# Causal attention: scores of two row groups issued alternately into two banks, and every other copy of the transposed probabilities on ScalarE

## Chip, cores and metric

The kernel runs on one core of a Trainium2 chip. The metric is the time of one execution on the device in microseconds (us). Three runs of the kernel before took 1093.84 us in the median (1093.32 to 1095.11).

## What is computed

A block of two layers over x (16 sequences of 128 rows, 256 wide): cross attention with 16 heads, a mixture of 8 experts, a causal attention with 16 heads of width 16, and a gated network with weights and activations rounded to FP8. Each adds to x. The change lies in the third part, cut here to what matters (q is the normalised x, latent_kv the context):

```
qp = q @ Wq.T
k, v = split(latent_kv @ Wkv_expand.T)
scores = einsum('bhqd,bhkd->bhqk', qh, kh) / sqrt(16)
scores = where(causal, scores, lowest)
attn = softmax(scores)
out = einsum('bhqk,bhkd->bhqd', attn, vh)
x = x + out.reshape(b, sq, 256) @ Wout.T
```

## The kernel before

Every engine runs an order written out by hand, and semaphores tie the engines together. There are four stages with a barrier after each of the first three; the third (lines 713 to 839 on TensorE, 1089 to 1151 on ScalarE, 1471 to 1575 on VectorE) is the causal attention.

Its unit of work is a row group: one sequence and 4 of its 16 heads. Four row groups (w = 0 to 3) make a sequence, 64 make the stage. Queries and keys of row group w lie in the 32 partitions from 32w on, so one score matmul contracts over 32 rows. A pipeline of 16 iterations a group, in a hardware loop with a part ahead and a part behind it, takes up one row group in each iteration i. Lags say which one a step works on:

- `project` (L715): in iterations 0, 1, 2 of each 8, queries and keys of two sequences into bank 6; ScalarE copies them out (`project`, L1092).
- `scores3` (L733), lag 4: a matmul of the mask with the identity opens bank w (L742), then 4 matmuls add the scores of 4 heads (L748). In 32-bit float each is 2 records in the trace, so a row group has 8. It waits for the exponentials of the row group that used the bank before.
- `row_max3` (L1476), VectorE, lag 4: the row maxima of the bank, negated. `exps3` (L1103), ScalarE, lag 4: 4 exponentials into prob3.
- `transpose3` (L752), lag 6: 4 transposes (L761) of the probabilities into bank 4, which is single: it waits for the copy of the row group before.
- `probs_out3` (L1487), lag 6: VectorE copies bank 4 to one of two halves of probT3 (L1495).
- `mix3` (L764), lag 8: probabilities times values, 4 matmuls in column strips of 32 (L776, 8 records). For w = 0 it waits for `mixed_out` (L1116) of the sequence before, ScalarE's copy of bank 5 after its last mix.
- Once a sequence, in iterations 0, 1 and 2 of each 4: `turn_back` (L790) and `normalise3` (L1505, L1508); `project_out` with two transposes (L819) and then two matmuls (L826); `add3` (L1522). `quantise_x` (L1534) spreads the next layer norm and the rounding over four iterations of VectorE (L1549 to L1565).
- Only in the first 11 iterations: `turn_weights` (L803, L809), `weights_hi` and `weights_lo`, which turn the weights of the last stage through bank 7 with the same three engines.

The order within an iteration is, on TensorE: project, scores, turned weights, mix, turn back, transposes, project out. On ScalarE:

```
project(g, i)
exps3(g, i)
mixed_out(g, i)
weights_hi(g, i)
ctx_out3(g, i)
```

and on VectorE:

```
row_max3(g, i)
weights_lo(g, i)
normalise3(g, i)
probs_out3(g, i)
add3(g, i)
quantise_x(g, i)
```

In the first stage `scores` (L527) does the like with 64 rows: its innermost loop goes over two heads, whose rows are partitions 0 to 63 and 64 to 127 and whose results go to banks 2 and 3 (L539).

Of the kernel before, what the change touches and what calls it, by code (L numbers as in the profile page):

```python
# [32 lines left out]
DC = D // P  # L33
# [28 lines left out]
def build(nc, a, out):  # L62
    with ExitStack() as ctx:
        def sb(name, shape, dt=F32):
            return ctx.enter_context(nc.sbuf_tensor(name, shape, dt))

        def sem(name):
            return ctx.enter_context(nc.semaphore(name))
# [8 lines left out]
        identb = sb("identb", [P, P], BF16)  # L77
        mask = sb("mask", [P, 4, P], BF16)
# [52 lines left out]
        def carve(region, at, parts, shape, dt=F32):  # L131
            n = int(np.prod(shape))
            if dt == BF16:
                v = region[0:parts, at:at + (n + 1) // 2].bitcast(BF16)
                v = v[:, 0:n]
            else:
                v = region[0:parts, at:at + n]
            names = "abcd"[:len(shape)]
            if len(shape) > 1:
                v = v.rearrange(f"p ({' '.join(names)}) -> p {' '.join(names)}",  # L140
                                **{k: s for k, s in zip(names[1:], shape[1:])})
            return v
# [51 lines left out]
        probT3 = carve(raw, 11520, P, [2, 4, P])  # L194
# [33 lines left out]
        def bank(i):  # L228
            return ps[:, i, :]

        def bank16(i):
# [39 lines left out]
        s3_mm, s3_max, s3_exp, t3_mm, t3_out = (sem("s3_mm"), sem("s3_max"), sem("s3_exp"), sem("t3_mm"),  # L271
                                                sem("t3_out"))
        o3_mm, o3_r, o3_out, u3_mm, u3_out, y3_mm, y3_add = (sem("o3_mm"), sem("o3_r"), sem("o3_out"),
                                                             sem("u3_mm"), sem("u3_out"), sem("y3_mm"),
                                                             sem("y3_add"))
# [17 lines left out]
        def wait(eng, s, v):  # L293

            if isinstance(v, int) and v <= 0:
                return
            eng.wait_ge(s, v)
# [21 lines left out]
        def stage(g, i, lag, steps, groups=NG):  # L319

            if isinstance(g, int):
                f = g * steps + i - lag
                if f < 0 or f >= groups * steps:
                    return None
                return f // steps, f % steps
            back = -((i - lag) // steps)
            return g - back, (i - lag) % steps
# [17 lines left out]
        STEPS3, NG3 = 16, 4  # L345
        S3, T3, O3, R3, U3, Y3 = 4, 6, 8, 9, 10, 11
# [99 lines left out]
        def _(pe):  # L446
            mm = nc.tensor.matmul
# [9 lines left out]
            for n, (kind, m) in enumerate(PREP):  # L457
# [4 lines left out]
                if kind == "x":  # L462
                    pe.wait_ge(xn_ready, GB * (m + 1))
                    for k in range(GB):
                        for c in range(DC):
                            last = nc.tensor.transpose(to[:, c, k * P:(k + 1) * P],
                                                       xn_all[:, (GB * m + k) % (NB // 2), c * P:(c + 1) * P],
                                                       ident[:])
                elif kind == "wc":
                    pe.wait_ge(ld_w if m < H0 // 2 else ld_wb, 32)  # L470
                    for c in range(DC):
                        last = mm(to[:, c, :], r_wq[:, m, c * P:(c + 1) * P], r_wkcq[:, m, :])
                elif kind == "qk":
                    pe.wait_ge(ld_w2, 16 * len(WEIGHTS2))
                    for k in range(4):
                        h = 8 * (m // 2) + m % 2 + 2 * k
                        r = slice(64 * (h % 2), 64 * (h % 2) + 64)
                        for half in range(2):
                            last = mm(to[:, k, half, :], r_wqrT[r, h // 2, half * HALF:(half + 1) * HALF],
                                      r_wkrT[r, h // 2, :])  # L480
                elif kind == "vo":
                    for k in range(2):
                        for odd in range(2):
                            h = 4 * m + 2 * k + odd
                            last = mm(to[64 * odd:64 * odd + 64, k, :], r_wkckv[:, h, :], r_woT[:, h, :])
                else:
                    pe.wait_ge(kv_ready, 2)
                    for k in range(4):
                        last = nc.tensor.transpose(to[:, k * P:(k + 1) * P],
                                                   kvd[:, 4 * m + k].rearrange("p a d -> p (a d)"), ident[:])  # L490
# [241 lines left out]

            def scores3(g, i):  # L733
                s = stage(g, i, S3, STEPS3, NG3)
                if s is None:
                    return
                grp, k = s
                f, half, b, w = STEPS3 * grp + k, 2 * grp + k // 8, k // 4 % 2, k % 4
                if k % 8 == 0:
                    pe.wait_ge(pj_out, 3 * half + 3)  # L740
                wait(pe, s3_exp, f - 3)
                mm(bank(w), identb[:], mask[:].rearrange("p k l -> p (k l)"), start=True, stop=False)  # L742
                r = slice(32 * w, 32 * w + 32)
                t = slice(b * P, (b + 1) * P)
                for ct in range(DC):
                    for e in range(2):
                        o = 2 * ct + e
                        last = mm(bank(w)[:, o * P:(o + 1) * P], q3[r, k // 8, e, ct, t], k3[r, k // 8, ct, t],  # L748
                                  start=False, stop=(o == 3))
                last.then_inc(s3_mm, 1)  # L750

            def transpose3(g, i):  # L752
                s = stage(g, i, T3, STEPS3, NG3)
# [76 lines left out]
            def body3(g, i):  # L830
                project(g, i)
                scores3(g, i)
                turn_weights(g, i)
                mix3(g, i)
                turn_back(g, i)
                transpose3(g, i)
                project_out(g, i)
# [79 lines left out]
        def _(act):  # L917
            def copy(o, i):
                return nc.scalar.activation(o, i, ACT.Copy)  # L919
# [172 lines left out]
            def project(g, i):  # L1092
                s = stage(g, i, 0, STEPS3, NG3)
                if s is None or i % 8 > 2:
                    return
                grp, u = s[0], i % 8
                half = 2 * grp + i // 8
                act.wait_ge(pj_mm, 3 * half + u + 1)
                wait(act, s3_mm, 8 * (half - 1))
                dst = k3[:, i // 8] if u == 2 else q3[:, i // 8, u]  # L1100
                copy(dst.rearrange("p c t -> p (c t)"), bank(6)).then_inc(pj_out, 1)

            def exps3(g, i):  # L1103
                s = stage(g, i, S3, STEPS3, NG3)
                if s is None:
                    return
                grp, k = s
                f = STEPS3 * grp + k
                act.wait_ge(s3_max, f + 1)
                wait(act, t3_mm, f - 3)  # L1110
                for o in range(4):
                    last = nc.scalar.activation(prob3[:, k % 4, o, :], bank(k % 4)[:, o * P:(o + 1) * P],  # L1112
                                                ACT.Exp, bias=nmax3[:, k % 4, o:o + 1])
                last.then_inc(s3_exp, 1)

            def mixed_out(g, i):  # L1116
                s = stage(g, i, O3, STEPS3, NG3)
                if s is None or s[1] % 4 != 3:
                    return
                b = 4 * s[0] + s[1] // 4  # L1120
                act.wait_ge(o3_mm, 4 * (b + 1))
                wait(act, r3_mm, b)
                copy(mixed.rearrange("p w t -> p (w t)"), bank(5)).then_inc(m3_out, 1)

            def weights_hi(g, i):
                if not isinstance(g, int) or g > 0 or i >= W_TURNS:
                    return
                act.wait_ge(w4_mm, i + 1)
                hi, _, src = turned(i)
                if i == W_TURNS - 1:  # L1130
                    copy(hi, src)
                    hi, _, src = last_turn
                copy(hi, src).then_inc(w4_hi, 1)

            def ctx_out3(g, i):
                s = stage(g, i, U3, STEPS3, NG3)
                if s is None or s[1] % 4 != 3:
                    return
                b = 4 * s[0] + s[1] // 4
                act.wait_ge(u3_mm, b + 1)  # L1140
                wait(act, y3_mm, b)
                copy(ctx3T.rearrange("p c t -> p (c t)"), bank(7)[:, 0:D]).then_inc(u3_out, 1)

            def body3(g, i):
                project(g, i)
                exps3(g, i)
                mixed_out(g, i)
                weights_hi(g, i)
                ctx_out3(g, i)
# [59 lines left out]
        def _(dve):  # L1209
            V = nc.vector  # L1210
# [11 lines left out]
            for b in range(NB):  # L1222
                last = V.bn_aggr(mv[:, b, :], st6[:, b, :])
# [107 lines left out]
            for j in range(2):  # L1331
                last = V.memset(wgu_n[LAST_ROWS:P, NF * j + NF - 1, :], 1.0)
# [153 lines left out]

            def probs_out3(g, i):  # L1487
                s = stage(g, i, T3, STEPS3, NG3)
                if s is None:
                    return  # L1490
                grp, k = s
                f = STEPS3 * grp + k
                dve.wait_ge(t3_mm, f + 1)
                wait(dve, o3_mm, f - 1)
                V.tensor_copy(probT3[:, k % 2].rearrange("p o t -> p (o t)"), bank(4)).then_inc(t3_out, 1)  # L1495

            def normalise3(g, i):
                s = stage(g, i, R3, STEPS3, NG3)
# [397 lines left out]
```

## Time and profile before

| | |
|---|---|
| median of 3 runs | 1093.84 us |
| lowest, highest | 1093.32, 1095.11 us |
| profiled execution, its own time from first to last instruction (the span) | 1091.5 us |
| TensorE (PE) busy, of it | 1006.2 us |
| VectorE (DVE) | 712.1 us |
| ScalarE (ACT) | 453.7 us |
| GpSimd (POOL) | 395.2 us |
| mean granted TensorE clock | 0.943 of full |

Busy time is the time in which an engine executes an instruction. The profile's page also cuts the span into 40 slices and gives each engine's share in tenths and the granted clock; the trace behind it gives each instruction's start and duration, and what it waited for. A record of a matmul lasts longer than its distance to the next one, since they are pipelined, so the cost of a matmul is read from start to start.

### The profile page before, as it was taken

How to read it: one execution, taken by the hardware profiler on the slowest of the kernel's cores; microseconds unless marked ns; L12 is line 12 of the kernel's file. 1: busy time of each engine (PE TensorE's matmuls, PEld its weight loads, DVE VectorE, ACT ScalarE, POOL GpSimd, SP SyncE). 2: the span in 40 equal slices, each digit the busy share in tenths (PEclk: the TensorE clock that was granted, in tenths of full speed). 3: DMA queues.
4: the chain of work that ended last, by engine and by line, in shares of the span. 5: the costliest groups of instructions: out<-in, count | busy, mean ns of one | idle time of the engine just before them, and what ended most of it. 6: DMA issues, size and time to landing. Idle time of an engine off the chain costs nothing.

```text
span 1091.5 us, 21391 instructions
## 1 busy us (share of the span) xinstructions
PE 1006.2 (92%) x7492; PEld 840.4 (77%) x7492; DVE 712.1 (65%) x1438; ACT 453.7 (42%) x1365; POOL 395.2 (36%) x446
## 2 busy tenths in 40 slices
PE   3999999999999999977878999987999999987997
PEld 3888888888888888866767888875777777765885
DVE  5577676767676767647996334342357777787984
ACT  2544343434343434344413443433334544443552
POOL 3165454545454545427734342530000000101331
PEclk9999999999999999997888999996579999998997
DMA  9210000000000000002020000000000000000000
GB/s 376 90 81 2 1 1 0 0 0 0 0 0 0 0 0 0 0 1 70 13 53 1 1 0 0 0 0 1 1 1 2 1 0 0 0 1 1 20 19 39
DMA packets 5384, 21.14 MB, mean 19 GB/s; under 512 B 1848, under 2 KB 2112, under 8 KB 4384
## 3 DMA queue, kind: packets, MB, share of 16 engines
q1 hardware_dynamic: 4224, 18.51, 4.5%
q0 software_dynamic: 544, 1.44, 0.5%
q10 hardware_dynamic: 576, 0.66, 0.2%
q8 instruction: 24, 0.39, 0.2%
q14 instruction: 16, 0.13, 0.0%
HBM read 18.51 MB, written 2.10 MB: 19 GB/s over the span
## 4 chain that ended last, share of the span: by engine, by line
PE 60%; issue 16%; DVE 12%; POOL 5%; ACT 4%; DMA 1%; ACTq 0%; POOLq 0%; DVEq 0%
PE ps L452 7%; PE ps L748 6%; PE ps L454 5%; PE ps L453 5%; PE ps L587 5%; POOL hT_lo L1767 4%; PE ps L522 4%; PE ps L539 3%; PE ps L761 3%; PE ps L568 2%; PE ps L776 2%; DVE arena L1258 2%; PE ps L553 2%; PE ps L826 1%; PE ps L742 1%
## 5 line engine op out<-in xcount | busy, mean ns | idle before, releaser
L1686 POOL TENSOR_TENSOR arena<-arena 96x256 f32<-96x256 f32 x256 | 208.9, 835 | 214.7 <-DVE arena L1258 214.6
L943 ACT ACTIVATE arena<-ps,arena 128x128 f32<-128x128 f32 x256 | 90.4, 365 | 198.6 <-DVE arena L1268 190.8
L1257 DVE TENSOR_TENSOR arena<-ps,rope_c 96x512 f32<-96x512 f32 x128 | 87.8, 686 | 128.3 <-PE ps L454 128.2
L452 PE MATMUL ps<-xn_lo,wc_hi 128*96 (+1 forms) x512 | 154.1, 301 | 1.0 <-ACTq L316 0.9
L919 ACT ACTIVATE arena<-ps 128x256 f32<-128x256 f32 (+2 forms) x260 | 110.0, 479 | 106.1 <-PE ps L553 44.7
L454 PE MATMUL ps<-xn_hi,wc_hi 128*96 (+1 forms) x512 | 143.4, 280 | 0.0
L453 PE MATMUL ps<-xn_hi,wc_lo 128*96 (+1 forms) x512 | 143.0, 279 | 0.0
L1767 POOL TENSOR_TENSOR hT_lo<-arena,hT_hi 128x512 fp32r<-128x512 f32 x64 | 83.7, 1330 | 111.4 <-ACT hT_hi L1054 111.3
L1112 ACT ACTIVATE late<-ps,arena 128x128 f32<-128x128 f32 x256 | 73.0, 368 | 103.9 <-DVE arena L1484 103.9
L452 PEld LDWEIGHTS ps<-xn_lo,wc_hi 128*96 128x96 f32 x512 | 82.3, 161 | 29.0 <-issue 18.5
L1384 DVE SCALAR_TENSOR_TENSOR x<-ps,arena,x 128x256 f32 (+1 forms) x128 | 53.1, 477 | 73.1 <-PE ps L454 73.0
L1053 ACT ACTIVATE arena<-ps,arena 128x512 f32<-128x512 f32 x64 | 44.0, 688 | 119.2 <-PE ps L454 118.2
L1258 DVE TENSOR_TENSOR arena<-ps,rope_s 96x512 f32<-96x512 f32 x128 | 86.6, 677 | 0.0
L452 PE MATMUL ps<-fc_lo,hT_hi 128*128 128x256 f32 x256 | 74.6, 291 | 10.6 <-POOL hT_lo L1767 8.5
L748 PEld LDWEIGHTS ps<-arena 32*128 32x128 f32 x512 | 67.0, 200 | 21.8 <-issue 21.8
L453 PEld LDWEIGHTS ps<-xn_hi,wc_lo 128*96 128x96 f32 x512 | 82.7, 162 | 0.4
L454 PEld LDWEIGHTS ps<-xn_hi,wc_hi 128*96 128x96 f32 x512 | 82.8, 162 | 0.0
L748 PE MATMUL ps<-arena 32*128 32x128 f32 x512 | 79.9, 299 | 0.0
L1282 DVE TENSOR_TENSOR arena<-arena 128x512 f32<-128x512 f32 x64 | 77.5, 1210 | 2.2
L454 PE MATMUL ps<-fc_hi,hT_hi 128*128 128x256 f32 x256 | 73.8, 288 | 0.0
L453 PE MATMUL ps<-fc_hi,hT_lo 128*128 128x256 f32 x256 | 73.8, 288 | 0.0
L522 PE MATMUL ps<-arena,wqk 96*64 96x256 f32 x512 | 69.4, 386 | 0.0
(206 smaller groups left out, 2244.1 us busy)
## 6 DMA issues: line engine op xcount, KB each, us to landing
arena<-in_L_ffn_fc_w SPq DMA_DIRECT2D x2, 2048.0 KB, 9.9
x<-in_x SPq DMA_DIRECT2D x2, 1024.0 KB, 7.5
arena<-in_L_xattn_Wq SPq DMA_DIRECT2D x2, 1024.0 KB, 12.5
arena<-in_L_xattn_Wo SPq DMA_DIRECT2D x1, 2048.0 KB, 22.9
out_x<-x SPq DMA_DIRECT2D x4, 512.0 KB, 2.6
arena<-in_L_xattn_w_kc_q SPq DMA_DIRECT2D x2, 768.0 KB, 14.0
arena<-in_L_xattn_W_qr SPq DMA_DIRECT2D x1, 768.0 KB, 17.0
arena<-in_L_ffn_w_down SPq DMA_DIRECT2D x1, 704.0 KB, 4.0
```

What stands on the lines that cost most here:

```text
L452: mm(o, w_hi, m_lo, start=start, stop=False)
L453: mm(o, w_lo, m_hi, start=False, stop=False)
L454: return mm(o, w_hi, m_hi, start=False, stop=stop)
L522: last = mm(bank(BB)[64 * h:64 * h + 64, 0:GT], wqk[:, 2 * p + h, half, :], roped[:, p % 2, h, half * GT:(half + 1) * GT], start=(half == ...
L748: last = mm(bank(w)[:, o * P:(o + 1) * P], q3[r, k // 8, e, ct, t], k3[r, k // 8, ct, t], start=False, stop=(o == 3))
L919: return nc.scalar.activation(o, i, ACT.Copy)
L943: last = nc.scalar.activation(prob[:, p % 4, k, :], bank(SB + k // 2)[:, (k % 2) * P:(k % 2 + 1) * P], ACT.Exp, bias=nmax[:, p % 2, k:k + ...
L1257: V.tensor_tensor(t1[:, h, :], q, rc, ALU.mult)
L1258: V.tensor_tensor(t2[:, h, :], q, rs, ALU.mult).then_inc(q_scaled, 1)
L1282: V.tensor_tensor(prob[:, p % 4], prob[:, p % 4], rinv[:, p % 2, :].unsqueeze(2).to_broadcast([P, 4, P]), ALU.mult).then_inc(p_norm, 1)
L1686: last = G.tensor_tensor(roped[:, p % 2, h, lo:lo + GT], t1[:, h, lo:lo + GT], t2[:, h, other:other + GT], ALU.add)
L1767: G.tensor_tensor(hT_lo[:, e % 2, m, :], hT[:, m, :], hT_hi[:, e % 2, m, :].bitcast(F32), ALU.subtract).then_inc(h_lo, 1)
```

## The change

```diff
             def scores3(g, i):
                 s = stage(g, i, S3, STEPS3, NG3)
-                if s is None:
+                if s is None or s[1] % 2:
                     return
                 grp, k = s
-                f, half, b, w = STEPS3 * grp + k, 2 * grp + k // 8, k // 4 % 2, k % 4
+                f, half, b, w0 = STEPS3 * grp + k, 2 * grp + k // 8, k // 4 % 2, k % 4
                 if k % 8 == 0:
                     pe.wait_ge(pj_out, 3 * half + 3)
-                wait(pe, s3_exp, f - 3)
-                mm(bank(w), identb[:], mask[:].rearrange("p k l -> p (k l)"), start=True, stop=False)
-                r = slice(32 * w, 32 * w + 32)
+                wait(pe, s3_exp, f - 2)
                 t = slice(b * P, (b + 1) * P)
-                for ct in range(DC):
-                    for e in range(2):
-                        o = 2 * ct + e
+                for w in (w0, w0 + 1):
+                    mm(bank(w), identb[:], mask[:].rearrange("p k l -> p (k l)"), start=True, stop=False)
+                for o in range(4):
+                    ct, e = o // 2, o % 2
+                    for w in (w0, w0 + 1):
+                        r = slice(32 * w, 32 * w + 32)
                         last = mm(bank(w)[:, o * P:(o + 1) * P], q3[r, k // 8, e, ct, t], k3[r, k // 8, ct, t],
                                   start=False, stop=(o == 3))
-                last.then_inc(s3_mm, 1)
+                        if o == 3:
+                            last.then_inc(s3_mm, 1)
...
+            def probs_out3(g, i):
+                s = stage(g, i, T3, STEPS3, NG3)
+                if s is None or s[1] % 2 == 0:
+                    return
+                f = STEPS3 * s[0] + s[1]
+                act.wait_ge(t3_mm, f + 1)
+                wait(act, o3_mm, f - 1)
+                copy(probT3[:, 1].rearrange("p o t -> p (o t)"), bank(4)).then_inc(t3_out, 1)
+
...
                 exps3(g, i)
+                probs_out3(g, i)
                 mixed_out(g, i)
...
             def probs_out3(g, i):
                 s = stage(g, i, T3, STEPS3, NG3)
-                if s is None:
-                    return
-                grp, k = s
-                f = STEPS3 * grp + k
+                if s is None or s[1] % 2:
+                    return
+                f = STEPS3 * s[0] + s[1]
                 dve.wait_ge(t3_mm, f + 1)
                 wait(dve, o3_mm, f - 1)
-                V.tensor_copy(probT3[:, k % 2].rearrange("p o t -> p (o t)"), bank(4)).then_inc(t3_out, 1)
+                V.tensor_copy(probT3[:, 0].rearrange("p o t -> p (o t)"), bank(4)).then_inc(t3_out, 1)
```

Even iterations issue the scores of two row groups, odd ones none. The copies of even row groups stay on VectorE, those of odd ones go to ScalarE, behind the iteration's exponentials. The sum is the same.

TensorE, in the loop of the stage, iterations 10 and 11 (L826 belongs to the sequence's output projection). Before:

```order
L742 MATMUL ps<-mask,identb 128x512 [waits s3_exp]
L748 MATMUL ps<-arena 128x128 x4
L776 MATMUL ps<-arena,late 32x128 [waits t3_out]
L776 MATMUL ps<-arena,late 32x128 x3
L758 REGISTER_ALU
L761 MATMUL ps<-ident,late 128x128 [waits t3_out,s3_exp]
L761 MATMUL ps<-ident,late 128x128 x3
L826 MATMUL ps<-arena 128x256 [waits u3_out]
L826 MATMUL ps<-arena 128x256
L742 MATMUL ps<-mask,identb 128x512 [waits s3_exp]
L748 MATMUL ps<-arena 128x128 x4
L776 MATMUL ps<-arena,late 32x128 [waits t3_out]
```

After the change (mix, transposes and L826 are now L778, L763 and L828):

```order
L744 MATMUL ps<-mask,identb 128x512 [waits s3_exp]
L744 MATMUL ps<-mask,identb 128x512
L749 MATMUL ps<-arena 128x128 x8
L778 MATMUL ps<-arena,late 32x128 [waits t3_out]
L778 MATMUL ps<-arena,late 32x128 x3
L760 REGISTER_ALU
L763 MATMUL ps<-ident,late 128x128 [waits t3_out,s3_exp]
L763 MATMUL ps<-ident,late 128x128 x3
L828 MATMUL ps<-arena 128x256 [waits u3_out]
L828 MATMUL ps<-arena 128x256
L778 MATMUL ps<-arena,late 32x128 [waits t3_out]
L778 MATMUL ps<-arena,late 32x128 x3
```

The second mask and the second row group's scores have moved ahead of the mix and transposes of iteration 10, and nothing is left between L828 and the mix of iteration 11.

ScalarE, in the same iterations (10 and 11) and the beginning of the next. Before:

```order
L1112 ACTIVATE late<-ps,arena 128x128 [waits t3_mm,s3_max]
L1112 ACTIVATE late<-ps,arena 128x128 x3
L1109 REGISTER_ALU
L1112 ACTIVATE late<-ps,arena 128x128 [waits t3_mm,s3_max]
L1112 ACTIVATE late<-ps,arena 128x128 x3
L1121 ISA
L919 ACTIVATE late<-ps 128x512 [waits r3_mm,o3_mm]
```

After the change (exponentials are L1114, copies L921):

```order
L1114 ACTIVATE late<-ps,arena 128x128 [waits t3_mm,s3_max]
L1114 ACTIVATE late<-ps,arena 128x128 x3
L1111 REGISTER_ALU
L1114 ACTIVATE late<-ps,arena 128x128 [waits t3_mm,s3_max]
L1114 ACTIVATE late<-ps,arena 128x128 x3
L921 ACTIVATE arena<-ps 128x512 [waits o3_mm,t3_mm]
L1132 ISA
L921 ACTIVATE late<-ps 128x512 [waits r3_mm,o3_mm]
```

The copy of the odd row group's transposed probabilities (the L921 into arena) has come between the exponentials and the copy of the mixed rows (the L921 into late).

## Rows read from the trace of the kernel before

**Rows 1.** Page, busy time of the engines, and the granted clock in 40 slices

```profile
PE 1006.2 (92%) x7492; PEld 840.4 (77%) x7492; DVE 712.1 (65%) x1438; ACT 453.7 (42%) x1365; POOL 395.2 (36%) x446
...
PEclk9999999999999999997888999996579999998997
```

**Rows 2.** Sums of a stretch: length, busy PE, PEld, DVE, ACT, POOL, clock, DMA

```profile
852.00:880.00 28.00, 27.33 (x238) 20.79 (x239) 21.60 (x56) 13.97 (x44) 3.33 (x9) 1.00 0.00 0
```

**Rows 3.** Timeline (start, busy, engine, line), TensorE: first mix of three sequences

```profile
866.47 0.42 PE L776 MATMUL ps<-arena,late 128*32 128x128 f32 x8
...
880.00 0.43 PE L776 MATMUL ps<-arena,late 128*32 128x128 f32 x8 [0.37 <-ACT late L919]
...
891.91 0.42 PE L776 MATMUL ps<-arena,late 128*32 128x128 f32 x8
```

**Rows 4.** Timeline, TensorE, one iteration and the next mask

```profile
875.92 0.38 PE L742 MATMUL ps<-mask,identb 128*128 128x512 bf16 x1
...
876.23 1.15 PE L748 MATMUL ps<-arena 32*128 32x128 f32 x8
...
877.32 0.42 PE L776 MATMUL ps<-arena,late 128*32 128x128 f32 x8
...
877.67 0.66 PE L761 MATMUL ps<-ident,late 128*128 128x128 f32 x4
...
878.16 0.38 PE L742 MATMUL ps<-mask,identb 128*128 128x512 bf16 x1
```

**Rows 5.** Timeline, TensorE, first stage: alternated scores and what follows

```profile
403.91 0.72 PE L539 MATMUL ps<-arena 64*128 64x128 f32 x8
404.55 0.16 PEld L452 LDWEIGHTS ps<-xn_lo,wc_hi 128*96 128x96 f32 x1
```

**Rows 6.** Timeline, three engines, from L826 to the mix at 880.00

```profile
875.06 1.03 PE L826 MATMUL ps<-arena 128*128 128x256 f32 x4
...
877.16 0.18 DVE L1550 BATCH_NORM_AGGREGATE late<-late 128x2 f32<-128x6 f32 x1
...
877.42 0.69 DVE L1484 TENSOR_REDUCE arena<-ps 128x4 f32<-128x512 f32 x1
...
878.23 1.14 ACT L1112 ACTIVATE late<-ps,arena 128x128 f32<-128x128 f32 x4 [1.97 <-DVE arena L1484]
...
879.24 0.61 ACT L919 ACTIVATE late<-ps 128x512 f32<-128x512 f32 x1
```

**Rows 7.** Timeline, VectorE, after the mix at 880.00

```profile
881.75 0.68 DVE L1495 COPY arena<-ps 128x512 f32<-128x512 f32 x1
...
883.61 0.69 DVE L1484 TENSOR_REDUCE arena<-ps 128x4 f32<-128x512 f32 x1 [0.21 <-DVE late L1559]
```

**Rows 8.** Timeline, TensorE at a granted clock of 0.50

```profile
800.21 0.63 PE L742 MATMUL ps<-mask,identb 128*128 128x512 bf16 x1
...
800.77 2.07 PE L748 MATMUL ps<-arena 32*128 32x128 f32 x8
...
802.77 0.66 PE L776 MATMUL ps<-arena,late 128*32 128x128 f32 x8
...
803.36 1.12 PE L761 MATMUL ps<-ident,late 128*128 128x128 f32 x4
...
804.27 0.63 PE L819 MATMUL ps<-ident,arena 128*128 128x128 f32 x2
```

**Rows 9.** A wait of TensorE (timeline), and sums around falls of the clock

```profile
795.60 0.63 PE L761 MATMUL ps<-ident,late 128*128 128x128 f32 x4 [0.76 <-DVE arena L1495]
...
794.00:797.00 3.00, 2.24 (x23) 1.56 (x22) 2.63 (x5) 0.99 (x5) 0.42 (x1) 0.99 0.00 0
797.00:801.00 4.00, 4.00 (x23) 2.77 (x22) 1.99 (x5) 1.84 (x6) 0.00 (x0) 0.50 0.00 0
...
878.00:882.00 4.00, 3.63 (x32) 2.63 (x31) 3.16 (x9) 2.76 (x9) 0.61 (x2) 1.00 0.00 0
...
974.50:978.00 3.50, 1.91 (x24) 1.38 (x26) 2.75 (x7) 1.85 (x6) 0.73 (x2) 0.98 0.00 0
```

## The prediction

> **What bounds the kernel now.** The page's table of engines comes first: TensorE (PE) is busy for 92% of the span, VectorE for 65%, ScalarE for 42% [rows 1]. The change touches only the third stage (causal attention, about 748 to 988 us), so the sums by stretch come next: from 852 to 880 TensorE works for 27.33 of 28 us at full clock, VectorE for 21.60, ScalarE for 13.97 [rows 2]. The timeline then gives the rhythm. The mix of a sequence's first row group (L776) starts at 866.47, 880.00 and 891.91 [rows 3]: a cycle of 8 iterations lasts 25.44 us, the first part of it (880.00 to 891.91) 11.91 and the second 13.53. TensorE waits only 0.37 us in it, for ScalarE before the mix at 880.00. So this stage is bound by TensorE, with two chains through the other engines close behind. About 162 us run in this rhythm (811 to 973), 6.4 cycles; before that come 16 iterations that also carry the turned weights, mostly at the low clock [rows 1].
>
> **What the alternation removes.** An iteration's scores are now a mask matmul, 0.31 us to the next start (875.92 to 876.23), and 8 records of L748, 1.09 us (876.23 to 877.32) [rows 4]: 1.40 us, so 2.80 for two row groups. After the change there are two masks, then 16 records that alternate between two row groups and two banks. The trace has this pattern in the first stage: L539 alternates two groups of 64 rows into two banks, and its 8 records take 0.64 us (403.91 to 404.55) where 8 of L748 take 1.09 [rows 5]. So a record of the other row group costs next to nothing; 16 alternated ones take what 8 take now, about 1.09. A second mask adds 0.21 (its 512 columns at 2.4 GHz) to the 0.31 of the first; the 0.10 between these two I read as the cost of changing from 128 rows to 32. Without scores between them, the odd iterations go from transposes of 128 columns straight to the mix in strips of 32, a change of shape that I price at the same 0.10. A pair: 0.21 + 0.31 + 1.09 + 0.10 = 1.7 us against 2.80. It saves 1.1 us, 4.3 us a cycle. If TensorE stayed the bound, the 32 pairs would give 35 us.
>
> **What the move to ScalarE costs.** VectorE loses 4 copies of 0.69 us a cycle and ScalarE gains 4 of 0.61; both have the time. The scores' own wait is one row group stricter than before, but the exponentials that it names belong to the pair before the last one issued, and end some 5 us earlier: nothing. What matters is the place of the copy. ScalarE's copy of an odd row group stands behind the exponentials of the iteration, and these wait for a row maximum that VectorE reaches only at the end of its own queue. Two serial chains follow.
>
> Chain one, from the L826 of an iteration to the mix of the next sequence. Before: L826 875.06, VectorE's add and statistics to 877.34, row maximum 877.42, exponentials 878.23, copy of the mixed rows 879.24, mix 880.00 [rows 3, 6]: 4.94 us. After: the maximum need not wait for scores (0.08 less), and the odd copy stands between exponentials and mixed rows. That copy delays the next by its 0.61 less the 0.13 by which ScalarE's instructions overlap, 0.48 [rows 6]. The chain becomes 5.3 us. TensorE's own work there falls from 4.5 to 3.4 us (L826 0.86, change of shape 0.10, mix 0.35, transposes 0.49, masks 0.52, scores 1.09) [rows 4, 6]. So it will stand idle for 1.9 us before that mix.
>
> Chain two, from that mix through the transposes, VectorE's normalisation, copy and quantisation, to the next row maximum: 880.00 to 883.61, 3.61 us [rows 3, 7]. Now ScalarE follows: maximum 0.69, gap 0.12, exponentials 1.01 until the next instruction, the odd copy, and 0.76 from a copy's start to TensorE [rows 6]. Together 6.19 us until the transposes of the following pair may start, since they need the bank that this copy empties. TensorE's own work up to there is 4.5 us (mix and transposes twice, L790's and L819's transposes, masks, scores, one more mix). So it waits 1.7 us: 0.7 before the odd transposes, which need VectorE's copy that starts 1.75 us after the mix (881.75) and takes 0.68, and 1.0 before the next even ones [rows 7].
>
> Sum of a cycle at full clock. First part: 6.19, transposes 0.50, chain one 5.3: 12.0 us (11.91 now). Second part: TensorE's own work from the mix to L826, 8.59 us now (866.47 to 875.06), less 1.1, 7.5 (more than chain two), then 5.3: 12.8 us (13.53 now). Cycle: 24.8 against 25.44. Of the 4.3 us of matmul time only 0.6 comes back; 6.4 cycles give -4 us.
>
> **The clock.** The new waits of 1.9 and 1.7 us are not free. The granted clock was 1.00 (2.4 GHz) over the whole rhythm, where TensorE was busy for 3.63 of the 4 us from 878 and more elsewhere. It was 0.50 (1.2 GHz) from 797, after a stretch in which TensorE was busy for 2.24 of 3.00 us, and it fell again within the stretch from 974.5 (mean 0.98), where TensorE was busy for 1.91 of 3.50 [rows 9]. After the change, the 4 us ahead of the mix hold the two masks, the scores and 1.9 us of nothing: thinner than what preceded the fall at 797. I expect a fall there in nearly every cycle. At the low level a mask takes 0.43 or, before scores, 0.56 us, the score records 2.00 (800.77 to 802.77), the mix 0.59, four transposes 0.91 [rows 8], against 0.21, 0.31, 1.09, 0.35 and 0.49. If the clock is low from 1.4 us after the mix, the odd transposes run from 2.5 to 3.4, L819 to 3.8, the masks to 4.8, the scores to 6.8, the mix to 7.4. The next even transposes start there instead of at 6.19 and last 0.4 longer: +1.6 us a cycle. If it is low from the mix itself, L790's transposes and VectorE's copy are 0.9 us later too: +2.5 us. The ends of this price are 0.2 (a short fall that the wait covers) and 5 (the low clock reaches the projections). I take 2.0, between the two cases, since the loop is denser at low clock than now and should win the clock back. Cycle 26.8, +1.4 us, times 6.4 = +9 us.
>
> The Trainium skill (TensorE: Matmul & The Clock Gate, "Why this matters for your kernels") speaks against such a fall: it asks to avoid idle gaps between bursts of matmuls that are longer than any forecast here, and by that rule the clock would hold and the sum would be 1086. The trace does not bear it out: the longest wait of TensorE there was the 0.76 us before 795.60 [rows 9].
>
> **The first 16 iterations.** They run mostly at half clock already. A pair saves 2 x 2.56 - (0.43 + 0.56 + 2.0 + 0.1) = 2.0 us there where TensorE is the bound [rows 8]. Of the six pairs, the first is bound by the chain over the turned weights (some 3.2 us an iteration), the last three by the chains above. Two or three save: -4 us, between 0 and -8.
>
> **Sum.** -4 and +9 make +5 us. The profiled execution spans 1091.5 us; the median of the runs is 1093.84, 2.3 us more for what lies around the span. I add the 5 to the median: 1099 us. The clean-up of the stage (973 to 988) and the last stage are taken as unchanged.
>
> **Rivals.**
> 1. The clock holds (chance 0.27). For it: the alternated records pack more columns into the time that TensorE works, and 6 of 10 us stay dense. Against: the fall at 797 [rows 9]. Then -4 and -4: 1086 us, faster. It decides where the low clock costs less than the 0.6 us that a cycle gains, with the first iterations' 4 us on top: up to 1.2 us a cycle the kernel is not slower.
> 2. The low clock persists (0.07): it is not won back before the projections, whose time doubles as well. 5 us a cycle: 6.4 x 4.4 - 4, about 1118 us.
> 3. TensorE stays the bound (0.03): the row maxima find VectorE free and the copies come early. -35 us, 1059. Against it: the order of both queues, which is fixed.
> 4. The alternated records do not overlap (0.03): 32 rows into one bank of 128 partitions behave unlike L539's 64. Then a pair saves only a switch, TensorE is not idle, the clock holds: 1092 to 1095 us.
> Left for my forecast: 0.60, with +2 to +15 us for most of it.
>
> **How the numbers follow.** A measurement of this kernel can tell 0.2%, 2.2 us, from no change. Faster by more: 0.25 of rival 1, rival 3, and 0.03 of the forecast (short falls): 0.31. Within: 0.10 of the forecast, rival 4, and the other 0.02 of rival 1: 0.15. Slower: the forecast's other 0.47 and rival 2: 0.54. The range must reach to rival 1 and, above, take in a price of 3.5 us a cycle: 1084 to 1110. The forecast alone would span 1094 to 1110.
>
> **What would show it.** In the new profile the 16 alternated records should end about 1.1 us after their start, in pairs a few ns apart. TensorE should wait for ScalarE's copies before the first mix of a sequence (1.9 us) and before the transposes of the next two iterations (1.7 us together); its busy share in the rhythm should fall from 98% to about 85%. The granted clock should drop to 0.50 once a cycle near that mix. The cycle should last 26.8 us (24.8 if the clock holds). I am wrong if the distance between the first mixes is below 24.5 us, if these waits are absent, or if the clock stays at 1.00 with them there.

## The result, and the profile after

The changed kernel took 1082.97 us in the median of 6 runs (1079.4 to 1090.73); beside it the kernel before took 1093.58 (1092.1 to 1095.11). The ratio is 0.992, with a 95% interval from 0.9894 to 0.9946: faster by 0.8%, where I had forecast slower by 0.5%. The measured 1083 us lies just under the range of 1084 to 1110. A second series gave 1082.0 against 1091.67, ratio 0.9923 (0.9896 to 0.995).

The first profiled execution took 1090.73 us and is the slowest of its series. Its page gives the totals and the granted clock, which answer to [rows 1]:

```profile
span 1088.7 us, 21388 instructions
...
PE 982.5 (90%) x7492; PEld 813.3 (75%) x7492; DVE 695.5 (64%) x1406; ACT 468.6 (43%) x1397; POOL 394.8 (36%) x446
...
PEclk9999999999999999997988999996689988879997
```

Its timeline over the end of one sequence and the start of the next, all engines, shows both chains (L828, L778, L792, L763, L921, L1496, L1114, L1506 are the lines that were L826, L776, L790, L761, L919, L1484, L1112, L1495):

```profile
864.31 1.03 PE L828 MATMUL ps<-arena 128*128 128x256 f32 x4
...
866.12 0.59 PE L744 MATMUL ps<-mask,identb 128*128 128x512 bf16 x2
...
866.60 0.69 DVE L1496 TENSOR_REDUCE arena<-ps 128x4 f32<-128x512 f32 x1
...
866.64 1.16 PE L749 MATMUL ps<-arena 32*128 32x128 f32 x16
...
867.32 1.15 ACT L1114 ACTIVATE late<-ps,arena 128x128 f32<-128x128 f32 x4 [1.81 <-DVE arena L1496]
...
868.34 0.61 ACT L921 ACTIVATE arena<-ps 128x512 f32<-128x512 f32 x1
...
868.82 0.62 ACT L921 ACTIVATE late<-ps 128x512 f32<-128x512 f32 x1
...
869.58 0.43 PE L778 MATMUL ps<-arena,late 128*32 128x128 f32 x8 [1.78 <-ACT late L921]
...
871.33 0.68 DVE L1506 COPY arena<-ps 128x512 f32<-128x512 f32 x1
...
872.16 1.09 PE L763 MATMUL ps<-ident,late 128*128 128x128 f32 x4 [0.71 <-DVE arena L1506]
...
873.20 0.69 DVE L1496 TENSOR_REDUCE arena<-ps 128x4 f32<-128x512 f32 x1 [0.21 <-DVE late L1570]
...
874.01 1.14 ACT L1114 ACTIVATE late<-ps,arena 128x128 f32<-128x128 f32 x4 [3.37 <-DVE arena L1496]
...
874.46 2.08 PE L749 MATMUL ps<-arena 32*128 32x128 f32 x16
```

Sixteen score records are busy for 1.16 us at full clock, as 8 were before [rows 4]. On ScalarE the odd copy (868.34) stands between the exponentials and the copy of the mixed rows (868.82), and TensorE waits 1.78 us for the latter before the mix at 869.58, then 0.71 us for VectorE's copy. From that mix to the row maximum are 3.62 us, as in [rows 3, 7]. At 874.46 the 16 records take 2.08 us: the clock is low, from 871.2 on. (In a cycle without a fall the third wait that I forecast, for ScalarE's odd copy, shows as well; it stands below.)

Sums of the same execution by stretch (length, busy PE, PEld, DVE, ACT, POOL, granted clock) show the fall; they answer to [rows 2, 9]:

```profile
852.00:880.00 28.00, 25.27 (x224) 18.04 (x226) 17.95 (x49) 14.61 (x45) 2.22 (x6) 0.84 0.00 0
...
867.00:870.00 3.00, 1.22 (x25) 0.86 (x22) 1.88 (x4) 2.62 (x8) 0.87 (x2) 1.00 0.00 0
870.00:874.00 4.00, 3.29 (x26) 2.38 (x24) 3.02 (x10) 0.64 (x3) 0.00 (x0) 0.65 0.00 0
874.00:881.50 7.50, 7.50 (x48) 5.22 (x47) 3.78 (x12) 3.05 (x10) 0.21 (x2) 0.50 0.00 0
881.50:884.00 2.50, 2.50 (x27) 2.04 (x27) 1.21 (x3) 2.16 (x7) 0.90 (x2) 1.00 0.00 0
```

TensorE works for 1.22 of 3 us, and then the clock goes from its 2.4 GHz level to 1.2 GHz, and is back only at 881.5, behind 7.5 us in which TensorE had no pause.

So the steps are there; where is the time? The starts of the turn-back transposes (L790, then L792), once a sequence, cut the stage into pieces. In us, from the timelines of three profiled executions:

| piece | before | after, 1st | after, 2nd |
|---|---|---|---|
| span's start to sequence 0's | 798.4 | 794.5 | 795.0 |
| to sequence 1's | 17.5 | 12.4 | 12.4 |
| to sequence 12's, 5.5 cycles | 140.6 | 142.8 | 137.6 |
| to sequence 15's | 28.6 | 33.4 | 32.0 |
| to the end | 106.4 | 105.6 | 103.1 |
| whole span | 1091.5 | 1088.7 | 1080.1 |

The 5.5 cycles, in which the forecast saw the loss, lose 2.3 us in one execution and gain 3.0 in the other. The 16 iterations up to sequence 1 gain 8.6 to 9.1 us in both. The last row is almost all of the last stage, which the change leaves alone; over the profiles of all kernels here it takes 102.9 to 106.4 us, so its 3.3 us in the second execution can't be credited to the change.

### The profile page after: what moved, and what is told of

It is laid out like the page before. It is cut to its first block, busy times and chain, and to the rows that moved or that the text cites. A ratio compares the mean times of both kernels' runs of the same rounds, so it can differ in the third digit from the quotient of the medians.

```text
span 1088.7 us, 21388 instructions
## 1 busy us (share of the span) xinstructions
PE 982.5 (90%) x7492; PEld 813.3 (75%) x7492; DVE 695.5 (64%) x1406; ACT 468.6 (43%) x1397; POOL 394.8 (36%) x446
## 4 chain that ended last, share of the span: by engine, by line
PE 56%; issue 17%; DVE 14%; ACT 6%; POOL 5%; DMA 1%; ACTq 0%; DVEq 0%; POOLq 0%
PE ps L452 7%; PE ps L587 5%; PE ps L454 5%; PE ps L453 5%; POOL hT_lo L1778 4%; PE ps L522 4%; PE ps L539 3%; PE ps L763 3%; PE ps L749 2%; PE ps L568 2%; DVE arena L1270 2%; PE ps L553 2%; PE ps L828 2%; PE ps L904 2%; PE ps L877 1%
## 5 line engine op out<-in xcount | busy, mean ns | idle before, releaser
L921 ACT ACTIVATE arena<-ps 128x256 f32<-128x256 f32 (+2 forms) x292 | 127.7, 496 | 102.5 <-PE ps L553 44.7
L1114 ACT ACTIVATE late<-ps,arena 128x128 f32<-128x128 f32 x256 | 73.2, 368 | 91.7 <-DVE arena L1496 91.4
L1801 POOL TENSOR_TENSOR late<-late,epst 128x1 f32<-128x1 f32 x16 | 3.1, 191 | 182.8 <-DVE late L1561 182.8
L452 PE MATMUL ps<-xn_lo,fc_hi 128*128 (+1 forms) x128 | 55.0, 430 | 12.4 <-DVE fc_lo L1340 9.4
```

What stands on the lines that cost most here:

```text
L452: mm(o, w_hi, m_lo, start=start, stop=False)
```

## Experiments

All were timed beside the kernel before; the last two on another chip, where it took 1092.29 us. "Cycle" is the distance of every other turn-back in the profiled execution.

**The change once more (after_again).** No edit.

> The changed kernel once more. Theory A (the granted clock falls once in some cycles, and its price depends on where in the cycle the fall lands): cycles between 24.7 and 27.6 us again, with another mix of them than in the first profile, and a time anywhere from 1079 to 1091 us. Theory B (the long cycles of 27.5 us are a property of the order of work, not of the clock): the same mix of cycles as in the first profile, and times within 2 us of each other.

Measured: 1082.0 us (1081.18 to 1083.43). Cycles of 24.6 to 24.7 us where the clock held and 24.6 to 25.3 where it fell; none of 27.5. One cycle without a fall, TensorE's rows with a wait, and the first mix of the sequence after it:

```profile
870.07 0.42 PE L778 MATMUL ps<-arena,late 128*32 128x128 f32 x8 [1.78 <-ACT late L921]
...
872.65 0.63 PE L763 MATMUL ps<-ident,late 128*128 128x128 f32 x4 [0.77 <-DVE arena L1506]
...
876.27 0.63 PE L763 MATMUL ps<-ident,late 128*128 128x128 f32 x4 [0.89 <-ACT arena L921]
...
881.99 0.43 PE L778 MATMUL ps<-arena,late 128*32 128x128 f32 x8 [0.33 <-ACT late L921]
```

These are the waits that the prediction put at 1.9, 0.7 and 1.0 us. The sums around the next fall, and of the cycle that holds it:

```profile
893.00:896.00 3.00, 1.27 (x15) 1.10 (x16) 1.51 (x4) 2.69 (x9) 0.03 (x1) 0.96 0.00 0
896.00:899.00 3.00, 2.56 (x17) 1.69 (x17) 2.67 (x10) 0.00 (x0) 0.00 (x0) 0.50 0.00 0
899.00:903.00 4.00, 3.93 (x44) 2.67 (x44) 2.97 (x8) 3.05 (x10) 0.00 (x0) 0.98 0.00 0
882.30:906.90 24.60, 21.86 (x219) 16.04 (x217) 17.30 (x49) 14.12 (x44) 2.22 (x6) 0.93 0.00 0
```

It is the same wait, but the clock is back before 903, and the cycle of 24.6 us is no longer than one without a fall. In the first profile the clock stayed low for 10 us twice (the one shown from 871 to 881) and made cycles of 27.5 us. What differs is where in the cycle the fall starts. The nine falls of the two profiles in the rhythm, counted from the start of the first mix (L778) of the sequence, with the time from that mix to the next sequence's, less the same piece in fill (the next experiment, where the clock held):

| fall starts | clock low for | piece longer by |
|---|---|---|
| 0.33 and 0.16 us before the mix | 3.4 us | 0.9 us |
| 0.35 after | 3.4 | 0.7 |
| 0.75 and 0.83 after | 3.4 | 0.3 and 0.2 |
| 1.03 and 1.16 after | 3.4 | 0.1 |
| 1.34 and 1.62 after | 10.2 | 3.0 and 2.9 |

Theory A holds in its own words: the order of work is the same, and the price depends on where in the cycle the fall lands. Why the late falls last three times as long, these runs don't show.

**The clock held by more work (fill).** Six matmuls whose results nobody reads, inside the wait before the first mix:

```diff
+                if k % 8 == 0:
+                    for _ in range(6):
+                        mm(bank(6), identb[:], mask[:].rearrange("p k l -> p (k l)"), start=True, stop=True)
```

> The whole change, and 6 more matmuls of 512 columns (1.3 us, results never read) after the scores of iterations 4 and 12 of 16, inside the wait of 1.9 us ahead of the first mix. Theory A (the wait makes the clock fall): the clock stays at 1.00 through the rhythm, the cycle is 24.6 to 25.0 us throughout, the time 1076 to 1081 us and closer together than without. Rival (the falls come from elsewhere): falls remain, and the kernel is no faster than the whole change.

Measured: 1079.21 us (1077.81 to 1082.87), ratio 0.9906 (0.9874 to 0.9939). In its profile the wait before the mix is 0.37 us and the clock 1.00 throughout:

```profile
807.00:957.00 150.00, 132.61 (x1335) 95.29 (x1352) 105.02 (x291) 87.09 (x265) 13.27 (x36) 1.00 0.00 1
```

Every cycle in it lasts 24.5 to 24.7 us, which confirms the sum of the cycle at full clock. The shorter waits are still there (0.77 us before the transposes at 872.73, 0.89 at 876.34) and bring no fall; so it is the wait before the mix, once filled, that the falls hung on. From sequence 1 to 12 this profile takes 135.7 us, the two of the change 142.8 and 137.6: the falls in the rhythm cost 7.1 and 1.9 us. The medians differ by 2.8 us, with ranges that overlap. "Closer together" did not come true: two of six runs took 1082.6 and 1082.9, at a mean granted clock of 0.951 and 0.953 against 0.956 to 0.959 in the others, so the filling may not have kept the clock up in every execution; only one was profiled.

**The alternation without the move (scores_only).** The changed `scores3`, all copies on VectorE:

```diff
-                probs_out3(g, i)
                 mixed_out(g, i)
...
-                if s is None or s[1] % 2:
+                if s is None:
...
-                V.tensor_copy(probT3[:, 0].rearrange("p o t -> p (o t)"), bank(4)).then_inc(t3_out, 1)
+                V.tensor_copy(probT3[:, k % 2].rearrange("p o t -> p (o t)"), bank(4)).then_inc(t3_out, 1)
```

> The change without the move of copies: all copies of transposed probabilities on VectorE, as before. Theory A (the two chains bind, and ScalarE's odd copy lies in both): without that copy the chain from L828 to the first mix is 4.9 us and the transposes of the next pair may start about 5.0 us after the mix; a cycle of some 23.0 to 23.5 us at full clock, so 6 to 11 us faster than the whole change, 1070 to 1078. Theory B (the move relieves VectorE and is part of the gain): slower than the whole change, 1085 or more.

Measured: 1071.11 us (1070.07 to 1073.55), ratio 0.983 (0.9799 to 0.986); cycles 23.3 to 23.6 us, and 23.9 to 24.1 with a fall of the clock, of which three come in the rhythm. The wait at the mix before the first of them (the clock is low from 863.6):

```profile
862.40 0.61 ACT L921 ACTIVATE late<-ps 128x512 f32<-128x512 f32 x1
...
863.16 0.43 PE L778 MATMUL ps<-arena,late 128*32 128x128 f32 x8 [1.35 <-ACT late L921]
```

Theory A: half of the change is worth twice the whole. The move costs 11 us here.

**The move without the alternation (copies_only).** `scores3` as before, the odd copies on ScalarE.

> The kernel before with only the move of the odd copies to ScalarE. Theory A: ScalarE's copy lengthens the chain to the first mix of a sequence by 0.5 us; TensorE, which waited 0.37 us there, waits 0.9: cycle 25.9 to 26.5, the kernel 3 to 7 us slower than before, 1097 to 1101. Theory B (the move relieves VectorE, the engine close behind): no slower than before, 1088 to 1094.

Measured: 1103.36 us (1101.65 to 1109.88), ratio 1.0132 (1.0096 to 1.0168). Cycles of 26.4 to 26.7 us, and 27.4 to 27.6 where the clock fell. Dearer than expected by some 7 us. Its profile loses 8.1 us from sequence 1 to 12 (three falls start there, beside waits of 0.79 to 0.87 us) and 4.2 from there to sequence 15. VectorE was relieved, and it did not help.

**Pairs in turn (pair_in_turn).** The two loops of the pair exchanged, so that 8 records of one row group come before 8 of the other:

```diff
-                for o in range(4):
-                    ct, e = o // 2, o % 2
-                    for w in (w0, w0 + 1):
+                for w in (w0, w0 + 1):
+                    for o in range(4):
+                        ct, e = o // 2, o % 2
```

> The whole change, but the 16 score records of a pair in turn: first the 8 of one row group, then the 8 of the other. Theory A (records of different rows overlap): the 16 records take 2.0 us instead of 1.09; some of the 0.9 us falls into TensorE's waits, so the cycle goes from 24.7 to 25.8 to 26.5 us and the time to 1088 to 1096 us. Rival (issuing in pairs, with fewer changes of shape and an earlier start, is what gains): within 2 us of the whole change.

Measured: 1089.01 us (1086.26 to 1093.42), ratio 0.998 (0.9964 to 0.9995). Cycles 25.4 and 25.9 us. Theory A: alternating itself is worth 6 to 7 us (by the ratios and by the medians). Its price for the records was too high: the 16 take 1.64 us in turn, not 2.0, against 1.09 alternated.

```profile
866.71 1.71 PE L749 MATMUL ps<-arena 32*128 32x128 f32 x16
868.35 0.43 PE L777 MATMUL ps<-arena,late 128*32 128x128 f32 x8
```

But the piece from sequence 0 to 1 takes 12.9 us here too, against 17.5 before. It is the pairing, not the overlap of records, that gains most there. The granted clock says how:

```profile
797.40:810.30 12.90, 12.49 (x109) 9.70 (x107) 6.63 (x14) 5.98 (x19) 1.12 (x3) 0.84 0.01 2
```

and for the same piece in the kernel before:

```profile
798.40:816.00 17.60, 17.60 (x111) 13.25 (x107) 7.80 (x17) 6.03 (x19) 1.13 (x3) 0.65 0.01 1
```

The same matmuls (x109 and x111); before, the low clock lasted from 797 to 810.6, here it ends some 7 us after it began. It is so throughout: this low stretch lasts 13.7 us in both profiles without pairs (before, copies_only) and 3.4 to 10.2 in the ten with pairs.

**The copy of the mixed rows first (mixed_first).** Two lines of ScalarE exchanged:

```diff
-                probs_out3(g, i)
                 mixed_out(g, i)
+                probs_out3(g, i)
```

> The whole change, with ScalarE's copy of the mixed rows ahead of its copy of the odd probabilities. Theory A (the odd copy delays the first mix of a sequence by its 0.5 us): TensorE's wait there 1.4 us instead of 1.9, the cycle 23.7 to 24.2 us at full clock instead of 24.7, the time 1075 to 1079 us. Rival (the mix is released by something else): no change of the cycle, 1080 to 1083 us.

Measured: 1072.59 us (1071.72 to 1072.79), ratio 0.9816 (0.9799 to 0.9834). Cycles 23.7 to 23.8 us. The copies and the mix in its timeline:

```profile
864.26 0.61 ACT L921 ACTIVATE late<-ps 128x512 f32<-128x512 f32 x1
...
864.73 0.62 ACT L921 ACTIVATE arena<-ps 128x512 f32<-128x512 f32 x1
865.02 0.43 PE L778 MATMUL ps<-arena,late 128*32 128x128 f32 x8 [1.28 <-ACT late L921]
```

The sums over the rhythm:

```profile
806.00:936.00 130.00, 112.94 (x1165) 83.73 (x1179) 94.83 (x265) 77.44 (x237) 12.17 (x33) 1.00 0.00 1
```

The wait is 0.5 us shorter, as priced, and the clock holds at 1.00, which the expectation didn't count on; the time is 2.4 us better than its near end. It is also level with scores_only (ratios of 0.9816 and 0.983, with overlapping intervals). So the move of copies as such costs next to nothing here; its 11 us lay in the place ahead of the mixed rows.

**Maxima and exponentials in pairs (max_exp_pair, scores_max_exp_pair).** Both row maxima at the head of VectorE's even iteration, both sets of exponentials at the head of ScalarE's; once with odd copies on ScalarE, once with all on VectorE:

```diff
-                if s is None:
+                if s is None or s[1] % 2:
                     return
-                grp, k = s
-                f = STEPS3 * grp + k
-                dve.wait_ge(s3_mm, f + 1)
+                for k in (s[1], s[1] + 1):
+                    f = STEPS3 * s[0] + k
+                    dve.wait_ge(s3_mm, f + 1)
...
```

> The whole change, and also the row maxima and the exponentials of both row groups in the even iteration, ahead of what else stands there. Theory A (the chains arise because the odd maximum stands at the end of VectorE's queue): the wait before the first mix goes, TensorE becomes the bound again in the second half, the cycle is 21.5 to 22.5 us, the time 1060 to 1068 us. Rival (VectorE's total work or the clock binds): the cycle stays over 23.5 us.

> The same pairing of maxima and exponentials, with all copies on VectorE. Theory A: as with the copies on ScalarE, a cycle of 21.5 to 22.5 us, since VectorE's 19.4 us of work still fit; 1059 to 1068 us. Rival (VectorE becomes the bound): a cycle of 22.5 to 24 us, slower than the version with odd copies on ScalarE, which would show that the move is worth something once the order is right.

Measured: 1079.17 us (1075.28 to 1082.68) and 1077.83 us (1075.81 to 1081.04), ratios 0.9878 (0.9841 to 0.9915) and 0.9857 (0.984 to 0.9875). Cycles of 22.6 to 23.1 us at full clock, near the expectation, but 25.7 to 25.8 wherever the clock fell. The wait in max_exp_pair, in its timeline:

```profile
874.01 0.63 PE L763 MATMUL ps<-ident,late 128*128 128x128 f32 x4 [1.87 <-DVE arena L1506]
```

The sums around it:

```profile
868.00:872.00 4.00, 4.00 (x54) 2.74 (x49) 2.68 (x10) 2.11 (x7) 1.11 (x3) 1.00 0.00 0
872.00:875.50 3.50, 1.57 (x19) 1.09 (x14) 3.29 (x11) 3.00 (x10) 0.00 (x0) 1.00 0.00 0
875.50:882.00 6.50, 6.50 (x45) 4.68 (x44) 3.61 (x11) 2.22 (x9) 0.20 (x2) 0.50 0.00 0
```

The rival was right about the time: the second maximum now delays VectorE's copy, and TensorE waits 1.87 us for that instead, with the same fall behind it. Between the two versions there is no difference that the intervals show.

**The odd maximum behind the copy (late_max_act, late_max_dve).** The place between: in the even iteration, but after VectorE's copy and ahead of its add and quantisation. late_max_act also has the mixed rows ahead of the odd copy on ScalarE; late_max_dve has all copies on VectorE.

```diff
                 row_max3(g, i, 0)
                 weights_lo(g, i)
                 normalise3(g, i)
                 probs_out3(g, i)
+                row_max3(g, i, 1)
                 add3(g, i)
                 quantise_x(g, i)
```

> The whole change, the mixed rows ahead of the odd copy on ScalarE, and the odd row maximum already in the even iteration, behind VectorE's copy and ahead of its add and quantisation. Theory A (both chains come from where the odd maximum and the odd copy stand): both chains fall under TensorE's own work, which waits 0.7 us for VectorE's copy and little else; a cycle of 21.7 to 22.3 us, the clock at 1.00, 1058 to 1064 us. Rival (pairing the maxima only moves the wait, as with both at the front): a new wait of 1 us or more, the clock falls, 1068 us or more.

> The same early odd maximum, with all copies on VectorE. Theory A: the odd copy now stands behind the quantisation, ready about 4.9 us after the first mix, still under TensorE's own 5.2 us; cycle 21.8 to 22.8 us, 1059 to 1067 us. Rival (VectorE, with 19.4 us of work in the cycle, becomes the bound): 23 us or more, and slower than the version with odd copies on ScalarE by 4 us or more: then the move of copies pays once its place in the queue is right.

Measured: 1060.14 us (1059.69 to 1060.67), ratio 0.9714 (0.9681 to 0.9746), and 1066.13 us (1064.25 to 1067.61), ratio 0.9766 (0.9731 to 0.9802). Cycles of 22.2 and of 22.5 to 22.7 us. late_max_act in the rhythm:

```profile
807.00:929.00 122.00, 113.04 (x1178) 84.11 (x1198) 91.65 (x263) 77.43 (x237) 11.96 (x33) 1.00 0.00 1
```

The clock holds, and TensorE works for 93% of the time. It beats the kernel before by 2.9% and the change by about 2%. Its timeline, TensorE's rows:

```profile
861.16 1.16 PE L749 MATMUL ps<-arena 32*128 32x128 f32 x16
862.25 0.43 PE L778 MATMUL ps<-arena,late 128*32 128x128 f32 x8
...
865.55 0.63 PE L763 MATMUL ps<-ident,late 128*128 128x128 f32 x4 [1.49 <-DVE arena L1506]
...
873.55 0.42 PE L778 MATMUL ps<-arena,late 128*32 128x128 f32 x8
```

The wait before the first mix of a sequence (862.25 and 873.55) is gone; the one for VectorE's copy is 1.49 us, not the 0.7 that I expected, and this time no fall follows. The order of the two also turns: once it is right, the move of copies to ScalarE is worth 6 us, where it cost 11 with the order of the change.

## Why the prediction was wrong, point by point

- **The alternation** was right: 16 records take what 8 took (1.09 us to the next instruction), and in-turn pairs cost 6 to 7 us more.
- **The two chains** were right, each within 0.1 us. L828 to mix: 5.27 us (864.31 to 869.58) for 5.3; mix to maximum 3.62 for 3.61; waits of 1.78, 0.77 and 0.89 us for 1.9, 0.7 and 1.0. TensorE's busy share in the rhythm is 87% in the second profile for "about 85%". The cycle at full clock, 24.8 in the sum, is 24.5 to 24.7 in fill and in the undisturbed cycles of the second profile. So was what follows: of the 4.3 us that a cycle's matmuls give back, 0.7 to 0.9 arrives.
- **The clock, first half:** that it falls after the new wait was right, and fill shows that it hangs on this wait. "In nearly every cycle" was right for the first profile, too much for the second, with 4 falls in the 5.5 cycles; there the same wait passed twice without one (before the mixes at 870.07 and 944.62).
- **The clock, second half, is the step that failed: its price.** I took 2.0 us a cycle, between a fall at the mix (+2.5) and one 1.4 us after it (+1.6), and let the low clock last until the next even transposes in both. Measured, it is the other way round: seven of nine falls started by 1.16 us after the mix, lasted 3.4 us and cost 0.1 to 0.9; the two at 1.34 and 1.62 us lasted 10.2 and cost 3.0 and 2.9. All together they cost 7.1 us in the first profile and 1.9 in the second, 1.3 and 0.3 us a cycle. That is near or under the 1.2 us at which, by the prediction's own sum, the kernel is not slower. The term "+9 us" for the rhythm measures +2.3 in the first profile and -3.0 in the second. My low end of 0.2 was near the typical case, my middle between that and the rare one: of 13 executions one took over 1084 us, and it is the first profile.
- **The first 16 iterations** were the second term mis-sized. I gave them -4 us, and said that the last pairs gain nothing, since the chains bind there. Up to sequence 0 they gain 3.4 to 4 us, as much as I gave to all of them. The piece behind it, 17.5 us before, was not bound by the chains but by TensorE at half clock; it takes 12.4 after: another 5 us. pair_in_turn gains 4.6 of them without alternating records. I had taken the low clock of the kernel before as given there, and priced only what a change does under it, not that a denser order ends it sooner. Why pairs end it sooner was not tested further.
- **The end of the stage**, taken as unchanged, loses 3.4 to 4.8 us, at a clock of 0.74 in the first profile against 0.94 before. In fill, where the clock is low for only 3.4 us of it, this piece takes 30.0 us against 28.6 before. So some 1.4 us are the new waits, and the other 2 to 3.4 come with the low clock.
- **The sum** of the second profile: -3.4, -5.1, -3.0, +3.4 and -3.3 in the last stage, together -11.4. The last term lies outside the change: the granted clock is low for 21 us of the last piece in the profile before, for 11 in this one. The kernel before also differs between executions (1084.29 to 1093.45 us in one series, the shorter ones at a higher mean clock), which its first 3 runs didn't show; only one was profiled, so where the others differ is open. Without that term the second profile gains 8.1 us. The loss at the end of the stage and the gain behind it, neither of them forecast, cancel by luck.
- **The rivals.** Rival 1, the clock holds: 1086 us; the time came out on its side, but for another reason, since the clock did fall. Its own premise, made true in fill, gives 1079. Rival 2, a low clock that lasts into the projections at 5 us a cycle, did not come: the longest cycles are some 3 us over the others. Rivals 3 and 4 fell with the first profile.
- **The Trainium skill** (TensorE: Matmul & The Clock Gate, "Why this matters for your kernels") asks to avoid idle gaps longer than any wait in the rhythm, and that rule was rightly doubted. The traces do not agree with it: here waits of 1.78 us, and 1.87 in max_exp_pair, come before a fall.

## What to carry to other kernels

When a bound engine gets faster and its work is handed around a ring of engines, add up the new waits from the order of each queue first; that short sum gave the cycle at full clock within 0.3 us here. Then look for the instruction that every chain shares and move that one (here the odd row maximum): the relief of an engine that merely looks busy cost 11 us in one order and gave 6 in another. And where such a wait can lower the clock, price the fall for each place in the cycle where it can start and for both its lengths, and ask also where the new order ends a low stretch that the old one had.

## What the runs showed of the hardware

- Score records over 32 rows, alternated between two row groups and two banks, overlap in full: 16 in 1.16 us, where 8 take 1.15.
- Waits of TensorE below 2 us were enough to halve the granted clock, but neither a wait's length nor the busy share of the rhythm tells whether it falls. Of 12 waits of 1.76 to 1.78 us before the mix in the two profiles of the change, 10 had a fall beside them; of 6 of 1.27 to 1.35 in scores_only (TensorE busy for 91%) 3 had; of 6 of 0.78 to 0.87 in copies_only 3. The 1.27 to 1.28 us of mixed_first (87%) and the 1.45 to 1.50 us of late_max_act (93%) had none. What decides it stays open.
- Falls after the same wait in the same instructions lasted 3.4 us, or 10.2 where they started over 1.3 us after the mix. They account for 5.2 of the 8.6 us between the two profiled executions of the change.
